# Routed expert tiles: the down product with both parts of W2 in one 512-column matmul and three result banks

## The diff under test

The high and low parts of the weights become two halves of one array, so that one matmul of 512 columns multiplies the high part of h by both parts of W2; the low part of h meets the high part of W2 in a second one of 256. A half tile's result then takes a whole bank: bank 4 for the first half of every tile, banks 5 and 7 in turn for the second. VectorE adds the two columns blocks of a bank in two dependent operations for each half. The first tile's four quarters are split ahead of the wait for the sent rows, and its tokens are loaded by the sync engine's queue instead of ScalarE's.

```diff
-        w_hi = sb("w_hi", [P, 2, QUARTERS * QW], F32R)
-        w_lo = sb("w_lo", [P, 2, QUARTERS * QW], F32R)
+        w_both = sb("w_both", [P, 2, 2, QUARTERS * QW], F32R)
+        w_hi, w_lo = w_both[:, 0, :, :], w_both[:, 1, :, :]
...
+        def w2_both(slot, f):
+
+            q, r = 2 + f // (FC // 2), f % (FC // 2)
+            return w_both[:, :, slot, q * QW + r * D:q * QW + (r + 1) * D]
+
+        def y_bank(slot, s):
+
+            return bank[4] if s == 0 else bank[5 + 2 * slot]
...
+            load_tokens(sp, 0, 0)
             load_tokens(sp, 1, 1)
...
-            act.wait_ge(tiles_done, 1)
-            for par in range(2):
-                act.wait_ge(sent[par], 16 * ROUTED * BATCHES // 2)
-            load_tokens(act, 0, 0)
             act.activation(gl_m, gl_m, ACT.Gelu)
-            for q in range(2):
+            for q in range(QUARTERS):
                 split_hi(W_MO, 0, q)
...
             tokens_hi(0, 0)
-            for q in range(2, QUARTERS):
-                split_hi(W_MO, 0, q)
...
-            for q in range(2):
+            for q in range(QUARTERS):
                 split_lo(W_MO, 0, q)
...
             def results(t, slot, at, n_put):
-                dve.wait_ge(moe_y_ready, t + 1)
                 dve.wait_ge(b2w_done, t + 1)
                 if n_put is not None:
                     dve.wait_ge(added[slot], 16 * SUBS * n_put)
-                for u in range(SUBS):
-                    last = dve.scalar_tensor_tensor(yt[:, slot, u, :], bank[4 + slot][:, u * D:(u + 1) * D],
-                                                    xt[:, at, u, D + 1:ROW], b2w[:, slot, u, :], ALU.mult, ALU.add)
-                last.then_inc(moe_y_done, 1)
+                for s in range(SUBS):
+                    dve.wait_ge(y_ready[s], t + 1)
+                    dve.scalar_tensor_tensor(yt[:, slot, s, :], y_bank(slot, s)[:, 0:D], xt[:, at, s, D + 1:ROW],
+                                             b2w[:, slot, s, :], ALU.mult, ALU.add).then_inc(y_half[s], 1)
+                    dve.wait_ge(y_half[s], t + 1)
+                    dve.scalar_tensor_tensor(yt[:, slot, s, :], y_bank(slot, s)[:, D:2 * D], xt[:, at, s, D + 1:ROW],
+                                             yt[:, slot, s, :], ALU.mult, ALU.add).then_inc(y_taken[s] if s == 0 else moe_y_done, 1)
...
             tokens_lo(0, 0)
-            for q in range(2, QUARTERS):
-                split_lo(W_MO, 0, q)
...
-            def moe_down(t, slot, u, first):
+            def moe_down(t, slot, u, first, n_taken):
                 pe.wait_ge(moe_lo, t * UNITS + u + 1)
                 if u % 2 == 0:
                     pe.wait_ge(w_lo_done[2 + u // 2], W_MO + t + 1)
-                if u == 0 and not first:
-                    pe.wait_ge(moe_y_done, t - 1)
-                for h in range(2):
-                    w = (w2_part(w_hi, slot, 2 * u + h), w2_part(w_lo, slot, 2 * u + h))
-                    for s in range(SUBS):
+                for s in ((1, 0) if u == 0 else (0, 1)):
+                    if u == 0 and s == 1 and not first:
+                        pe.wait_ge(moe_y_done, t - 1)
+                    if u == 0 and s == 0 and n_taken is not None:
+                        pe.wait_ge(y_taken[0], n_taken)
+                    for h in range(2):
                         at = slice(h * TILE + s * P, h * TILE + (s + 1) * P)
-                        last = product(bank[4 + slot][:, s * D:(s + 1) * D], (h_hi[:, u, at], h_lo[:, u, at]), w,
-                                       u == h == s == 0, u == UNITS - 1 and h == 1)
-                if u == UNITS - 1:
-                    last.then_inc(moe_y_ready, 1)
+                        pe.matmul(y_bank(slot, s)[:, :], h_hi[:, u, at], w2_both(slot, 2 * u + h),
+                                  start=(u == h == 0), stop=False, skip_group_check=True)
+                        last = pe.matmul(y_bank(slot, s)[:, 0:D], h_lo[:, u, at], w2_part(w_hi, slot, 2 * u + h),
+                                         start=False, stop=(u == UNITS - 1 and h == 1), skip_group_check=True)
+                    if u == UNITS - 1:
+                        last.then_inc(y_ready[s], 1)
...
                     if u >= 2:
-                        moe_down(t, slot, u - 2, m < 2)
+                        moe_down(t, slot, u - 2, m < 2, t if m else None)
```

More of the change, by code:

```diff
@@ L202, in program @@
         tokens_ready, tokens_hi_done, tokens_lo_done = sem("tokens_ready"), sem("tokens_hi_done"), sem("tokens_lo_done")
-        moe_ready, moe_gelu, moe_hi, moe_lo, moe_y_ready, b2w_done, moe_y_done = (sem(n) for n in (
-            "moe_ready", "moe_gelu", "moe_hi", "moe_lo", "moe_y_ready", "b2w_done", "moe_y_done"))
+        moe_ready, moe_gelu, moe_hi, moe_lo, b2w_done, moe_y_done = (sem(n) for n in (
+            "moe_ready", "moe_gelu", "moe_hi", "moe_lo", "b2w_done", "moe_y_done"))
+        y_ready, y_half, y_taken = ([sem(f"{n}{s}") for s in range(SUBS)] for n in ("moe_y_ready", "moe_y_half", "moe_y_taken"))
         x1_out = sem("x1_out")
@@ L1551, in moe_step @@
                     if u >= 2:
-                        moe_down(t, slot, u - 2, m < 2)
+                        moe_down(t, slot, u - 2, m < 2, t if m else None)
                     elif m:
-                        moe_down(t - 1, 1 - slot, UNITS - 2 + u, False)
+                        moe_down(t - 1, 1 - slot, UNITS - 2 + u, False, None)
             turn(0, 1)
@@ L1565, in _ @@
             for u in range(UNITS - 2, UNITS):
-                moe_down(TILES - 1, 0, u, False)
+                moe_down(TILES - 1, 0, u, False, None)
 def pack_weights(w1, w2):
```

## The program it belongs to

```python
for e in range(E):                                   # E = 8, K = 2
    w_e = jnp.sum(jnp.where(top_i == e, top_v, 0.0), axis=-1)
    h = jnp.einsum('bsh,mh->bsm', x, W1[e]) + b1[e]  # 256 -> 1024
    h = jax.nn.gelu(h, approximate=False)
    y = jnp.einsum('bsm,hm->bsh', h, W2[e]) + b2[e]  # 1024 -> 256
    out = out + y * w_e[..., None]
```

## The kernel as it stood

| what | value |
|---|---|
| time, median of 3 runs | 971.53 us (970.32 to 971.61) |
| the profiled execution: its own time, its span | 971.21 us, 969.4 us |
| TensorE busy | 916.2 us (95%) |
| VectorE busy | 534.4 us (55%) |
| ScalarE busy | 490.0 us (51%) |
| 800 to 840 us: PE, DVE, ACT busy of 40 us | 40.00, 29.96, 33.38 |
| 800 to 840 us: granted TensorE clock, DMA share | 1.00, 0.86 |
| 660 to 680 us (before the first routed tile): PE busy, granted clock | 1.84 of 20 us, 0.50 |

### Profiler output for the unedited kernel

The page is one execution under the profiler, slowest core; times in us unless marked ns, Lnnn a source line. Parts: engine busy times, 40 slices in busy tenths (PEclk is TensorE's granted clock), DMA queues, the critical chain, the costliest instruction groups (busy, mean ns, idle before and its releaser), DMA issues.

```text
span 969.4 us, 16079 instructions
## 1 busy us (share of the span) xinstructions
PE 916.2 (95%) x6037; PEld 832.0 (86%) x6037; DVE 534.4 (55%) x929; ACT 490.0 (51%) x797; POOL 234.7 (24%) x135
## 2 busy tenths in 40 slices
PE   6899998999999999999999999981899999999995
PEld 3778776888888888889999999971899999999995
DVE  4754446322232233225566766654777777777772
ACT  4533234322242233225555555522788888888882
POOL 2100003030010000001113333323044444444443
PEclk9899999999999999999999999985899999999998
DMA  7210004979232002005456566305688888888862
GB/s 254 75 40 1 1 1 134 250 181 264 66 126 91 0 18 70 0 0 169 138 160 186 178 195 181 125 28 158 216 231 228 231 231 233 231 232 235 229 177 33
DMA packets 55552, 135.60 MB, mean 140 GB/s; under 512 B 8680, under 2 KB 25832, under 8 KB 55502
## 3 DMA queue, kind: packets, MB, share of 16 engines
q1 hardware_dynamic: 42878, 107.21, 36.6%
q0 software_dynamic: 12352, 27.43, 12.8%
q10 hardware_dynamic: 272, 0.26, 0.1%
HBM read 105.10 MB, written 29.79 MB: 139 GB/s over the span
## 4 chain that ended last, share of the span: by engine, by line
PE 88%; DVE 4%; DMA 3%; ACT 2%; issue 1%; POOL 1%; POOLq 0%; SPq 0%; ACTq 0%; DVEq 0%
PE bank L1153 27%; PE bank L1155 26%; PE bank L1154 26%; PE bank L1517 1%; DMA out<-big 1%; DMA big<-routed_x 1%; PE bank L1282 1%; PE bank L1454 1%; PE bank L1192 1%; PE bank L1435 1%; DMA routed_x<-rows,small 1%; PE bank L1363 1%; DVE w_lo L624 1%; PE bank L1220 1%; PE bank L1200 1%
## 5 line engine op out<-in xcount | busy, mean ns | idle before, releaser
L1153 PE MATMUL bank<-act_hi,w_hi 128*128 128x256 f32 (+2 forms) x912 | 294.6, 323 | 3.9 <-DVE act_lo L989 2.1
L1155 PE MATMUL bank<-act_hi,w_lo 128*128 128x256 f32 (+2 forms) x912 | 288.1, 316 | 0.0
L1154 PE MATMUL bank<-act_lo,w_hi 128*128 128x256 f32 (+2 forms) x912 | 288.0, 316 | 0.0
L630 DVE SCALAR_TENSOR_TENSOR h_lo<-bank,h_hi 128x512 fp32r<-128x512 f32 x192 | 132.3, 690 | 276.4 <-ACT h_hi L367 276.3
L367 ACT ACTIVATE h_hi<-bank 128x512 fp32r<-128x512 f32 x192 | 114.4, 597 | 330.1 <-PE bank L1155 267.5
L1153 PEld LDWEIGHTS bank<-act_hi,w_hi 128*128 128x128 f32 x912 | 176.2, 193 | 16.9 <-DVE act_lo L989 2.5
L1155 PEld LDWEIGHTS bank<-act_hi,w_lo 128*128 128x128 f32 x912 | 176.1, 193 | 10.5
L1154 PEld LDWEIGHTS bank<-act_lo,w_hi 128*128 128x128 f32 x912 | 176.4, 193 | 10.1
L1153 PE MATMUL bank<-h_hi,w_hi 128*128 128x512 f32 (+1 forms) x512 | 179.4, 350 | 2.7 <-DVE h_lo L630 2.7
L1154 PE MATMUL bank<-h_lo,w_hi 128*128 128x512 f32 (+1 forms) x512 | 173.0, 338 | 0.0
L1155 PE MATMUL bank<-h_hi,w_lo 128*128 128x512 f32 (+1 forms) x512 | 173.0, 338 | 0.0
(11 more groups left out here) (161 smaller groups left out, 948.8 us busy)
## 6 DMA issues: line engine op xcount, KB each, us to landing
raw<-in_w_moe SPq DMA_DIRECT2D x92, 512.0 KB, 4.8
raw<-in_w_ex SPq DMA_DIRECT2D x64, 512.0 KB, 4.1
routed_x<-rows POOLq DMA_DIRECT2D x2, 8385.0 KB, 44.1
raw<-in_w_sh SPq DMA_DIRECT2D x12, 512.0 KB, 4.1
big<-routed_x SPq DMA_DIRECT2D x22, 258.0 KB, 4.0
big<-in_moe_b SPq DMA_DIRECT2D x23, 128.0 KB, 5.3
big<-in_cond_w SPq DMA_DIRECT2D x8, 260.0 KB, 4.1
big<-in_xT SPq DMA_DIRECT2D x4, 512.0 KB, 5.1
```

What stands on the lines that cost most here:

```text
L630: dve.scalar_tensor_tensor(h_lo[:, u % RING, :], bank[u % RING][:, :], 0.0, h_hi[:, u % RING, :].bitcast(F32), ALU.max, ALU.subtract).then ...
L1153: pe.matmul(out, a_hi, b_hi, start=start, stop=False, skip_group_check=True)
L1154: pe.matmul(out, a_hi, b_lo, start=False, stop=False, skip_group_check=True)
L1155: return pe.matmul(out, a_lo, b_hi, start=False, stop=stop, skip_group_check=True)
```

## Expected

The prediction took TensorE to bound the routed tiles. From 971.5 us it took 4.9 for shorter matmuls and added 27.5 for the wait, with start and end cancelling: 994 us, range 983 to 1001.

## Measured

The kernel now needs 2.5% more time.

The changed kernel takes 994.47 us (median of 4 runs, 993.91 to 995.09), the kernel before 970.92 us beside it: a ratio of 1.0253 (95% interval 1.024 to 1.0266), 23.6 us slower. The profiled execution took 993.91 us with a span of 991.1 us.

A forecast was written before the change was run, and what follows sets the result against it.

The forecast's parts named there:

- the wait: Routed tiles: TensorE stands until VectorE has taken the last tile's first half from the shared bank; 1.3 us, 21 tiles, 27.5 us.
- VectorE's extra work: End of the kernel: two more result operations on VectorE cost about 0.6 us, set against the gain at the start.
- The term of the wide matmul: Down product: one matmul of 512 and one of 256 columns replace three of 256; 0.013 us in 16 places, 23 tiles: 4.9 us saved.
- The start: Kernel start: freeing VectorE from the low parts before it turns to the tokens gives some 0.7 us.
- The rival: Routed tiles: VectorE reaches results in time, leaving only the shorter matmuls and 966.5 us; faster was given 0.07.

## Afterwards

### Why the prediction was right, and which of its terms were off

The forecast was 994 us (983 to 1001) and the kernel took 994.5 us, 23.6 us more than before. Its main term, the wait, holds in mechanism and in size. Two smaller terms were mis-sized by 2 to 3 us each, in opposite directions; that the sum comes out within half a us is in part luck.

**The main cause.** In the changed kernel the first half of every routed tile accumulates in one and the same PSUM bank, and TensorE may not start the next tile's first half before VectorE has read the old one. VectorE reaches it late: in program order the results stand behind the low part of the second weight quarter, which hangs on ScalarE's high part of that quarter, and that stands behind the gelu of up unit 1 of the same tile. In the trace TensorE waits for that read 21 times, and each costs 1.36 us (1.26 of standing, 0.10 behind it): 28.6 us. With a fourth bank, so that first halves alternate like the second ones, and with VectorE's operations and their order left alone, the wait vanished, a tile took 11.85 instead of 13.20 us, and the time fell to 966.15 us, 3.3 us under the kernel before instead of 23.6 over it. So the shared bank is worth 26.9 us (23.6 + 3.3) by the runs. The forecast was 1.3 us in each of 21 tiles, 27.5 us.

**VectorE's extra work** was held to cost only about 0.6 us at the end, apart from its place in the wait. Doing each result operation twice in the kernel before, where TensorE waits for no result, cost 0.7 us (0.2 to 3.0), in an engine that had room: 29.96 us busy of 40; a tile took 11.95 us as before. From the start of TensorE's last matmul to GpSimd's put of the last tile it is 1.96 us in the kernel before, 2.99 us with each operation done twice, and 2.38 us in the changed kernel, where VectorE takes the first half while TensorE is still at the second: 0.4 us. Behind the shared bank, the second operation on the first half is the last 0.5 us of each wait, which the forecast counted in.

**The term of the wide matmul was mis-sized.** The step priced the pair of 512 and 256 columns from rows of uniform stretches, 0.23 us (0.227 over a longer row, 250.03 to 252.07 us) and 0.120 us, and saved 0.013 us in each of 368 places, given as 4.9 us (0.013 x 368 is 4.8). In the changed kernel a wide matmul ahead of a narrow one takes 0.235 to 0.24 us, a down unit of four pairs 1.41 instead of 1.44 us, so 0.0075 us a place and 2.8 us in all. With the bank wait out of the way, three narrow matmuls instead of the pair cost 1.9 us (968.05 against 966.15, 0.7 to 3.3 by the scatter of the runs); by those two traces a tile takes 11.95 instead of 11.85 us, 2.3 us in 23 tiles. The Trainium skill, page "TensorE: Matmul & The Clock Gate", section "Back-to-back issue gap", gives 262 cycles for 256 columns and 518 for 512 at full clock, for a matmul by itself; by it, as an estimate, a pair would save 6 cycles a place, 0.04 us a tile and 0.9 us in all. The traces here gave 0.10 us a tile, more than twice that, and 0.120 us for 256 columns where 262 cycles are 0.109 us; the measurement decides.

**The start was mis-sized too.** The step counted on 0.7 us from splitting the first tile's weights ahead of its tokens. That piece was there (2.52 to 1.79 us from the transposes to the tokens' low part), but the start alone, put into the kernel before, gained 2.6 us (1.7 to 4.0): it was 2.74 instead of 3.56 us from the issue of the first tile's token load to its transposes as well, a piece that the sum left out. The two make 1.55 us; where the other 1 us comes from stays open. That the gain at the start and the cost at the end would cancel, as the sum had it, missed: 2.6 against 0.4 us. With the terms as measured, 970.9 - 2.3 + 28.6 - 2.6 + 0.4 = 995.0 us, against 994.5.

**The rival**, that VectorE would reach the results in time and leave 966.5 us, did not come about with three banks and this order of VectorE's work: TensorE waited 21 times. That the kernel with a fourth bank took nearly that time, 966.15 us, doesn't bear the rival out: VectorE is as late there as before, and the time is made up of other terms, the start's 2.6 us and the matmuls' 2 us. Taking the results earlier, ahead of the second quarter's low part, removed the bank wait too, but the kernel took 982.47 us: that low part came later, held back the load of its quarter, and the tokens behind it in the same queue, and TensorE waited 15.8 us for tokens instead.

What else stays open is why the pair of a wide and a narrow matmul costs 0.005 to 0.007 us more than the two widths in rows of their like (0.352 to 0.354 us, by the down unit and by the tile, against 0.347).

### What to carry to other kernels

When an output takes more PSUM, count the banks that are left for alternation, and trace the reader's program order back to the writer: here a bank with one copy put the reader's whole chain onto the writer's path once per tile, 1.36 us against 0.10 to 0.12 us saved per tile by the wider matmuls. The missing bank was there to be found: the token transposes could share the bank of the fourth up unit, and the kernel with that took 966.15 us. Before an operation is moved ahead in an engine's order, look at what the one that it overtakes releases, loads queued behind it included: here that cost 15.8 us of waits for tokens.

### What the runs showed of the hardware

When the low part of a weight quarter on VectorE and GpSimd's weighing of the next bias overlap, the one that started later takes longer. In the changed kernel GpSimd's operation, which the results release, starts first each time (first VectorE, then GpSimd):

```profile
804.95 1.69 DVE L628 TENSOR_TENSOR w_both<-raw,w_both 128x1024 fp32r<-128x1024 f32 x1
```

```profile
804.52 1.04 POOL L1132 TENSOR_TENSOR big<-big 128x512 f32<-128x512 f32 x1 [7.74 <-DVE big L1006]
```

The other three low parts of the tile take 1.23 us. With the results taken ahead of the second quarter's low part, that low part starts first and keeps its time, GpSimd's operation takes 1.95 instead of 1.04 us, and the next low part, which starts behind it, 1.47:

```profile
801.69 1.22 DVE L628 TENSOR_TENSOR w_both<-raw,w_both 128x1024 fp32r<-128x1024 f32 x1
802.82 0.69 DVE L1015 TENSOR_TENSOR h_lo<-bank,h_hi 128x512 fp32r<-128x512 f32 x1
803.42 1.47 DVE L628 TENSOR_TENSOR w_both<-raw,w_both 128x1024 fp32r<-128x1024 f32 x1
```

```profile
801.86 1.95 POOL L1132 TENSOR_TENSOR big<-big 128x512 f32<-128x512 f32 x1 [7.00 <-DVE big L1006]
```

In the changed kernel the overlap was off TensorE's path, and cost nothing that the runs show.
